# Reordering VectorE's work in a fused cross-attention and expert-FFN layer: startup constants, one quad's adds, two last adds

## The edit

Three places in VectorE's list change; no operation is added or taken away, and the other engines' lists stay as they are. First, the ten operations on constants go from ahead of the batch loop into `constants()`, called at the end of batch 0's iteration; the statistics of batch 1's norm go behind batch 0's query subtractions, and its apply behind the key subtractions. Second, in quad 2 the first two down adds go between the two multiplications of the first activation and the add behind them. Third, quads 12 and 13 (`soon_sum`) do their fourth down add ahead of the second activations; before, quad 12 did it behind them, and quad 13 left it to quad 14, behind `a_tile`.

```diff
+def soon_sum(q):
+    return q in (12, 13)
+
 def late_sum(q):
-    return 2 <= q < QUADS - 1 and q + 1 not in ROUTED_ON_ODD
+    return 2 <= q < QUADS - 1 and q + 1 not in ROUTED_ON_ODD and not soon_sum(q)
...
                 for j in range(2):
                     at = slice(2 * j, 2 * j + 2)
                     lo_of(s_q_hi, s_q_lo, 2 * b + j + 1, qt_lo[:, at, :], bank[j][:], qt_hi[:, at, :])
+                if part.first:
+                    dve.wait_ge(s_x1_in, 16)
+                    norm_stats(ST, 2 * ST)
...
                 key_lo(1)
+                if part.first:
+                    norm_apply(1)
...
                 if part.first:
                     dve.wait_ge(s_xr, 16)
                     norm_stats(2 * ST, NT)
+                    constants()
+
+            def constants():
+                dve.wait_ge(s_const, 4)
+                step(nc.vector.tensor_scalar(row_group_i[:], row_i[:], HALF_E - 1, 3, ALU.bitwise_and,
+                                             ALU.logical_shift_right))
+                step(nc.vector.tensor_copy(row_group[:], row_group_i[:]))
+                step(nc.vector.tensor_scalar(group_mask[:], col_group[:], row_group[:, 0:1], None, ALU.is_equal))
+
+                dve.wait_ge(s_small, 16)
+                step(nc.vector.tensor_copy(inv_f[:], inv_raw[:]))
+                step(nc.vector.tensor_scalar(inv_neg[:], inv_f[:], 0.0, float(E), ALU.is_lt, ALU.mult))
+                step(nc.vector.tensor_tensor(inv_f[:], inv_f[:], inv_neg[:], ALU.add))
+                step(nc.vector.tensor_copy(expert_f[:], expert_i[:]))
+                step(nc.vector.tensor_scalar(pick[:], inv_f[:], expert_f[:, 0:1], None, ALU.is_equal))
+                step(nc.vector.tensor_tensor(fold[:], ident[:, 0:E], ident[:, E:2 * E], ALU.add))
...
             for m in range(1, 3):
                 for j in range(2):
                     weight_lo(m, j)
-            (the same constants)
-            dve.wait_ge(s_x1_in, 16)
-            norm_stats(ST, 2 * ST)
-            norm_apply(1)
             dve.wait_ge(s_gain, 1)
...
                 nc.vector.tensor_tensor(sums[:, ACTED], sums[:, ACTED], sums[:, SUM_1], ALU.mult).then_inc(s_prod, 1)
+                if q == 2:
+                    add_down(below)
                 scaled(quad, 0, sums[:, ACTED])
+                if q == 2:
+                    add_down(below + 1)
                 dve.wait_ge(s_m3, q + 1)
                 nc.vector.tensor_tensor(sums[:, SUM_2], sums[:, SUM_2], psum_c[:], ALU.add).then_inc(s_c12, 1)
...
                 if q >= 2:
-                    for n in range(early, 3):
+                    for n in range(2 if q == 2 else early, 3):
                         add_down(below + n)
+                if q >= 2 and soon_sum(q):
+                    add_down(below + 3)
                 if q == 1:
                     second_sum(quads[2])
                     a_tile(quads[2])
                 elif q >= 2:
                     second_activations(quad)
-                if q >= 2 and not late_sum(q):
+                if q >= 2 and not late_sum(q) and not soon_sum(q):
                     add_down(below + 3)
```

## The program it belongs to

```python
# x: 8 x 256 x 512, ctx: 8 x 256 x 512; all float32
def _L0_xattn_ref(x, mask, k_cache, v_cache, wq, wk, wv, wo):      # k_cache = v_cache = ctx
    q, k_new, v_new = x @ wq.T, x @ wk.T, x @ wv.T
    k = jnp.concatenate([k_cache, k_new], axis=1)                  # 512 keys per batch
    v = jnp.concatenate([v_cache, v_new], axis=1)
    attn = jax.nn.softmax(jnp.einsum('bqd,bkd->bqk', q, k) * scale, axis=-1)
    return jnp.einsum('bqk,bkd->bqd', attn, v) @ wo.T

def _L0_ffn_ref(hidden, gate_w, mask_up_w, gate_proj_w, up_proj_w, down_proj_w, inv_map):
    scores = jax.nn.softmax(x @ gate_w.T, axis=-1)                 # 2048 tokens, E = 64
    topk_w, topk_idx = jax.lax.top_k(scores, 8)
    w_e = zeros.at[rows, topk_idx].add(topk_w)
    flat = w_e[:, inv_map]                                         # 8 groups of 8
    scalar = flat.sum(-1)
    soft = jax.nn.softmax(jnp.where(flat == 0, -1e9, flat), axis=-1)
    xg = x[:, None, :] + jnp.einsum('ngi,ghi->ngh', soft, mask_up_w)
    g = jnp.einsum('ngh,gih->ngi', xg, gate_proj_w)                # 352 inner rows per group
    u = jnp.einsum('ngh,gih->ngi', xg, up_proj_w)
    d = jnp.einsum('ngi,ghi->ngh', jax.nn.silu(g) * u, down_proj_w)
    return jnp.einsum('ng,ngh->nh', scalar, d)

x = x + jnp.tanh(g_xattn[0]) * _L0_xattn_ref(_layernorm(x), mask, ctx, ctx, wq, wk, wv, wo)
x = x + jnp.tanh(g_ffn[0]) * _L0_ffn_ref(_layernorm(x), gate_w, mask_up_w, ...)
```

## The kernel as it stood

| | before |
|---|---|
| median of 3 runs | 1065.21 us |
| profiled execution, its own time / its span | 1064.01 us / 1062.2 us |
| PE busy (matmuls) | 1046.7 us, 99% of the span |
| DVE busy (VectorE) | 747.4 us, 70% |
| POOL busy (GpSimd) | 615.6 us, 58% |
| ACT busy (ScalarE) | 389.5 us, 37% |
| granted TensorE clock | 9 of 9 tenths in all 40 slices |

### Its profile

The page is one execution under the profiler, slowest core; times in us unless marked ns, Lnnn a source line. Parts: engine busy times, 40 slices in busy tenths (PEclk is TensorE's granted clock), DMA queues, the critical chain, the costliest instruction groups (busy, mean ns, idle before and its releaser), DMA issues.

```text
span 1062.2 us, 14524 instructions
## 1 busy us (share of the span) xinstructions
PE 1046.7 (99%) x5394; PEld 889.4 (84%) x5394; DVE 747.4 (70%) x1315; ACT 389.5 (37%) x651; POOL 615.6 (58%) x545
## 2 busy tenths in 40 slices
PE   8999999999999999999999999999999999999998
PEld 8889988988988778888887888888888888888887
DVE  7874655676678788788789888765666665666655
ACT  5334324334434434243424342333333333332331
POOL 2112102122435976768878987778668677668661
PEclk9999999999999999999999999999999999999999
DMA  9112225256786314123236332593321211221202
GB/s 335 73 40 99 61 50 149 62 135 144 238 251 198 118 36 56 66 77 35 95 107 81 121 104 97 170 296 114 114 75 48 75 59 44 75 74 48 75 28 80
DMA packets 114277, 111.64 MB, mean 105 GB/s; under 512 B 20896, under 2 KB 96672, under 8 KB 114208
## 3 DMA queue, kind: packets, MB, share of 16 engines
q1 hardware_dynamic: 113840, 110.58, 35.7%
q10 hardware_dynamic: 368, 0.15, 0.1%
HBM read 79.05 MB, written 31.65 MB: 104 GB/s over the span
## 4 chain that ended last, share of the span: by engine, by line
PE 85%; DVE 10%; issue 2%; DMA 1%; ACT 1%; SPq 0%; DVEq 0%
PE bank L84 37%; PE bank L1712 32%; PE bank L1525 8%; PE bank L1718 4%; PE bank L1544 2%; DVE tmp L1364 1%; PE bank L1726 1%; DVE a_stack L1355 1%; DMA wv_raw<-in_w_qkvo 1%; DVE a_tmp L1347 1%; DVE a_stack L1353 1%; DVE tmp L1481 1%; PE bank L1596 1%; DVE tmp L1390 1%; DVE xres L1371 1%
## 5 line engine op out<-in xcount | busy, mean ns | idle before, releaser
L1712 PE MATMUL bank<-x2t,wgu_hi 128*128 128x512 f32 x1144 | 353.0, 390 | 0.0
L665 POOL TENSOR_TENSOR wgu_lo<-wgu_raw,wgu_hi 128x768 fp32r<-128x768 f32 (+2 forms) x143 | 215.4, 1518 | 81.9 <-ACT wgu_hi L818 80.2
L1712 PEld LDWEIGHTS bank<-x2t,wgu_hi 128*128 128x128 f32 x1144 | 214.8, 188 | 44.3
L1712 PE MATMUL bank<-x2t,wgu_lo 128*128 128x512 f32 x572 | 224.3, 392 | 1.1 <-DVE tmp L1422 0.8
L818 ACT CAST wgu_hi<-wgu_raw 128x512 fp32r<-128x512 f32 (+1 forms) x129 | 93.6, 727 | 224.3 <-PE bank L1718 185.3
L1371 DVE TENSOR_TENSOR xres<-xres,bank 128x512 f32<-128x512 f32 x175 | 119.4, 683 | 49.7 <-PE bank L84 49.2
L84 PE MATMUL bank<-wd_hi,at_second 128*128 128x512 f32 x336 | 130.8, 389 | 0.0
L1712 PEld LDWEIGHTS bank<-x2t,wgu_lo 128*128 128x128 f32 x572 | 107.4, 188 | 24.3 <-issue 1.6
L637 POOL TENSOR_TENSOR kt_lo<-ctxt_raw,kt_hi 128x256 fp32r<-128x256 f32 x32 | 23.4, 762 | 138.9 <-ACT kt_hi L826 138.9
L1364 DVE TENSOR_TENSOR tmp<-tmp,scalars 128x512 f32<-128x512 f32 x88 | 101.3, 1151 | 3.3 <-DMA scalars<-scals 0.3
L84 PE MATMUL bank<-wd_hi,at_first 128*128 128x512 f32 x256 | 100.0, 391 | 1.5 <-DVE xres L1371 1.0
(11 more groups left out here) (219 smaller groups left out, 2249.1 us busy)
## 6 DMA issues: line engine op xcount, KB each, us to landing
wgu_raw<-in_w_gate_up SPq DMA_DIRECT2D x43, 512.0 KB, 4.1
wd_raw<-in_w_down SPq DMA_DIRECT2D x22, 512.0 KB, 5.2
a_stacks<-a_stack SPq DMA_DIRECT2D x22, 192.0 KB, 1.9
a_stack<-a_stacks SPq DMA_DIRECT2D x22, 192.0 KB, 4.0
ctxt_raw<-in_ctx_t SPq DMA_DIRECT2D x8, 512.0 KB, 11.3
ctx_raw<-in_ctx SPq DMA_DIRECT2D x8, 512.0 KB, 8.1
x<-x_raw SPq DMA_DIRECT2D x8, 512.0 KB, 8.3
sums_raw<-x SPq DMA_DIRECT2D x16, 256.0 KB, 3.8
```

The source lines that it names most:

```text
L665: last = nc.gpsimd.tensor_tensor(wgu_lo[:, part], raw_of(quad)[:, part], f32(wgu_hi[:, part]), ALU.subtract)
L1712: last = nc.tensor.matmul(out_bank[:], stationary, moving, start=begins and n == 0, stop=n == len(pairs) - 1, skip_group_check=True)
```

## Measured

Change in run time: -0.28%.

The kernel after took 1062.36 us in the median of 8 runs (1060.27 to 1067.76), against 1065.34 us before (8 runs, 1064.68 to 1066.12). The ratio is 0.9972, with a 95% interval from 0.9960 to 0.9985: 3.0 us faster, 1.6 to 4.3 by the interval. The profiled execution took 1062.40 us; its span is 1060.6 us, 1.6 us less than before.

A forecast was written before the change was run, and what follows sets the result against it. The prediction took TensorE, busy for 99% of the span, as the bound, so only its gaps could be won. Terms of 2.41 + 1.04 + 0.82 = 4.27 us, partly eaten by small waits, gave about 1061.2 us, within 1059.8 to 1063.2.

The forecast's parts named there:

- Batch 0: Ahead of the first scores, TensorE's whole idle gap goes because the key subtractions are done near 25 us: 2.41 us.
- Quad 2: The third down product no longer waits for the first add, which moves ahead of a multiplication: 1.04 us.
- the masked-tile wait behind it moves along and stays: TensorE's wait for the masked tile, behind the third down product's wait, shifts with it and remains: nothing counted.
- Quads 12 and 13: Stack transposes stop waiting for the preceding quad's fourth add, 0.82 us; the later quad's own add counts for nothing.
- delays that tile by as much: Quad 13's own fourth add leaves one place behind the masked tile but delays that tile equally: nothing counted.

## Looking back

### Why the prediction was right in sum and wrong in two of its three terms

The main cause of the measured outcome (3.0 us faster, 1.6 to 4.3) is VectorE's place in two queues that TensorE waited for: batch 0's key subtractions (2.5 us) and quad 2's first down adds (2.3 us). About 1 us of that was given back by the third move, of the last adds in quads 12 and 13. The sizes are read from the traces, and the first two are borne out by runs of each part alone.

**Batch 0: right.** The prediction counted the whole gap of 2.41 us ahead of the first scores, which VectorE caused by doing constants and a norm ahead of the key subtractions. With this part alone, the time from first projection to first score fell from 19.68 to 17.20 us, and the kernel was 3.4 us faster (2.1 to 4.7); runs at the same granted clock differ by 2.3. The constants (nine operations in the diff, not ten), which moved ahead of batch 1's queries, cost nothing: VectorE took 2.11 us over them there (53.38 to 55.49) instead of 3.37, and it still idled 0.89 us before batch 1's first row maximum, with TensorE to wait for. That holds where TensorE came sooner, too: with this part alone it was 1.34 us ahead of the kernel before at the first score, and 1.47 at quad 2.

**Quad 2: mechanism right, size wrong.** The prediction counted 1.04 us, the wait of a down product for VectorE's first add. The step that failed was "the masked-tile wait behind it moves along and stays" (a masked tile is made by four VectorE operations, and TensorE's soft products wait for it). The wait for the first add was worth 1.04 us, and 0.3 to 0.5 us of it came back as the fourth down product waited for the second add; but the masked tile's wait of 1.27 us in quad 3 went as well. The whole came to 2.3 us in the trace of the whole change, and with this part alone the kernel was 2.3 us faster (1.4 to 3.4). The masked tile's four VectorE operations took 3.1 us instead of 5.3, because their place against GpSimd's work had shifted: one of them (128x128 elements) took 0.29 us where it had taken 1.36 beside a GpSimd subtraction.

**Quads 12 and 13: wrong in sign.** The prediction counted 0.82 us for quad 13's stack transposes, which had waited for quad 12's fourth add, and zero for quad 13's own add, which "delays that tile by as much". The transposes did come 0.9 us earlier. But with them the product came earlier that lets ScalarE copy the next weights, and so GpSimd's weight subtraction, while the masked tile came no earlier by VectorE's list. The two met: the tile's cast took 1.60 us instead of 0.36, and TensorE waited 0.91 us for the tile. Quad 14's masked tile, now behind quad 13's add, made it lose another 0.8 us or so. Three pairs of traces that differ in this part give 0.9 to 1.0 us lost on balance. The times rule out the gain and agree with a loss, but don't show its size: with this part alone the kernel was 1.5 us slower (between 0.2 faster and 3.2 slower, the medians 0.2 apart); with the rest of the change and not this part it was 5.1 us faster (3.8 to 6.4).

That VectorE's operations within SBUF stretch beside GpSimd's is read from the durations: the cast took 0.36 us alone, 1.60 and 1.95 us beside the same GpSimd subtraction of 1.85 us, while VectorE's 128x512 adds into x, which read PSUM, took 0.67 to 0.69 us with and without GpSimd beside them. All 107 casts that began inside a GpSimd operation ended 0.21 to 0.23 us behind it, so the cast is held until about the end of that operation, and not slowed in proportion to it; the 0.21 us are less than the 0.36 that it takes alone. No run took GpSimd's work away, so this step rests on the rows. The Trainium skill's page "SBUF — State Buffer", section "SBUF: two separate sides", states that VectorE, in a 2-port mode or with two inputs from SBUF (against a GpSimd instruction that reads SBUF), and GpSimd share a port pair that whichever starts first holds for its whole instruction while the other blocks. The trace agrees, as the stretched cast ended 0.21 us behind GpSimd's instruction.

**The end result near the forecast is partly luck.** The terms that were wrong (1.3 us too little in quad 2, 1.8 us too much in quads 12 and 13) nearly cancel, and 2.5 + 2.3 - 1.0 is 3.8 us. The profiled execution showed only 1.6, for its projections began 1.0 us late, when a load of weights came late, and then ran at the half clock, losing 1.35 us more. The old gap would have hidden the second loss: with 1.7 us of idle transposes put on TensorE ahead of it, the kernel before started its scores at 29.52 us instead of 29.50. Closing the gap also took this cushion away. It would not have hidden the late start: with only the adds of quads 12 and 13 moved, which keeps the gap, the projections began 0.86 us late and the first score 0.88 us late. And a half-clock spell explains little of the distance from 3.8 to 3.0 us: six of the eight runs of the kernel after had a granted clock of 1.0 throughout, and their median of 1061.74 us is only 0.6 below that of all eight. The granted clock of the runs before that they were timed against is not on record, nor how late their loads came, so the rest stays open; 3.8 us also lies inside the interval.

### What to carry to other kernels

A gap of the busiest engine that hangs on the place of one operation in another engine's list is worth its length, if the operations that stood ahead of it find slack elsewhere; read that slack off the waiting engine's idle time at the new place. When the gap closes, all that the busiest engine releases starts sooner too, so look what GpSimd will then be doing beside VectorE's SBUF operations: the same cast cost 0.36 us here in one place and 1.6 in another. Put each part of a change to the test alone, since a part that loses can hide in a sum that wins.

### What the runs showed of the hardware that was not expected

- A masked tile of four VectorE operations took from 2.1 us (543.52 to 545.64, kernel before, quad 13) to 5.3 us (quad 3), by what GpSimd did beside it. Over the eight traces, two of the four, when they began inside a GpSimd operation, ended a fixed time behind it: the cast 0.21 to 0.23 us, and the last, which takes 0.55 us alone, 0.41 to 0.42 us.
- After idle times of 0.98 and 1.53 us at the start, with 1.1 us of transposes between them, TensorE's granted clock fell to 0.50 between 11.3 and 14.7 us, and the projections in it lost 1.35 us. In four other traces TensorE idled 1.4 to 1.8 us ahead of the first projection, and the granted clock stayed at 1.0 behind it.
- A store that landed in 4.2 to 9.2 us in seven traces took 15.07 us in another execution and held up TensorE for 5.8 us; the granted clock fell behind that wait, which cost 2.2 us more.
